# Attention with four heads in row tiles of 32, in a decoder layer on one core

## What was changed

A head takes 32 rows (high part and raw value, transposed) instead of 64 with three blocks of 16. One transpose takes four heads, so that head a of a group lies on partitions 32a to 32a + 31. ScalarE rounds the transposed tile to q_hi or k_hi, and VectorE makes q_lo and k_lo from it. A score is the sum of two products over 32 rows, and four heads are multiplied one after the other, each in its own row tile of 32 and with its own PSUM bank. The causal mask is added in the same way, by 16 bf16 products over 32 rows for each block. A block of m or s fills four banks, two pairs of three; tr, qk, m, s, up and y share these three pairs in the order of PAIR_TURNS. There are 12 blocks of each kind, where there were 48 banks. The row of ones that takes in the maxima comes by a DMA into k_lo. The orders of all engines are new, and the first up turn comes after the last s turn.

```diff
 H, DH = 16, 16
-PAIRS = H // 2
-SLOT = 64
-KROWS = 3 * DH
-SHIFT = SLOT + KROWS
-FILLS = PAIRS // 2 + PAIRS
+ROWS = 32
 G = 4
 NG = H // G
+BLOCKS = 3
...
+PAIR_TURNS = """
+    qk.1 tr.0 tr.1 m.0 m.1 m.2 tr.2 tr.3 s.0 m.3 s.1 m.4 s.2 m.5 tr.4 tr.5 m.6 s.3 m.7 s.4 m.8 s.5 s.6 s.7 s.8 tr.6
+    m.9 tr.7 m.10 m.11 s.9 s.10 s.11 up.0 up.1 up.2 up.3 y.0 up.4 up.5 up.6 up.7 up.8 up.9 up.10 up.11 up.12 up.13
+    up.14 up.15 up.16 up.17 up.18 up.19 up.20 up.21 up.22 up.23 up.24 up.25 up.26 up.27
+""".split()
...
-        causal_b = sb("causal_b", [P, P], BF16)
+        later_q = sb("later_q", [P, 4, P], BF16)
+        later_k = sb("later_k", [P, 4, P], BF16)
+        ones = sb("ones", [4, S])
+        minus_lo = sb("minus_lo", [P, 1])
...
-        rot = sa("rot", [P, 2, 2 * H, DH])
-        stk = sa("stk", [P, 2, 2 * H, SLOT], F32R)
-
-        q_t = sa("q_t", [P, 2, PAIRS, 2, S], F32R)
-        k_t = sa("k_t", [P, 2, PAIRS, S], F32R)
+        stk = sa("stk", [P, 2, 2 * H, 2 * DH])
+        sa("gap", [P, 1536])
+
+        both_t = sa("both_t", [P, 2, 4, NG, S], F32R)
+        q_lo, q_hi, k_hi, k_lo = [both_t[:, :, i] for i in range(4)]
+        prob = sa("prob", [P, 2, 4, 512])
         negm = sa("negm", [P, NT, H])
-        negm_t = sa("negm_t", [H, 2, NT, P], F32R)
+        negm_t = sa("negm_t", [4, 2, 2, S], F32R)
         v_st = sa("v_st", [P, 2, NT, H, 3, VP], BF16)
-        prob = sa("prob", [P, 2, 3, 512])
...
-        prob_lo = sa("prob_lo", [P, 2, 3, 512], FP16)
+        prob_hi = sa("prob_hi", [P, BLOCKS, 4, 512], FP16)
...
+        def pairs_of(turn):
+
+            name, n = turn.split(".")
+            if name == "up":
+                return [int(n) % 2]
+            if name == "y":
+                return [2]
+            taken = sum({"m": 2, "s": 2, "tr": 1, "qk": 1}.get(t.split(".")[0], 0) for t in PAIR_TURNS[:PAIR_TURNS.index(turn)])
+            return [(taken + i) % 3 for i in range(2 if name in ("m", "s") else 1)]
...
+                elif part == "one":
+
+                    sp.wait_ge(s["sm_max"], 2 * BLOCKS * (b + 1))
+                    sp.dma_start(k_lo[0:P:ROWS, b % 2].bitcast(F32), ones[:, None, :].broadcast_to([4, NG, S]))\
+                        .then_inc(s["ones_ok"], 16)
...
                     eng.wait_ge(s["rope_ok"], n + 1)
                     if n >= 2:
-                        eng.wait_ge(s["stk_hi"], 2 * (n - 1))
-                        eng.wait_ge(s["stk_lo"], n - 1)
-                    eng.tensor_tensor(rot[:, n % 2].rearrange("p g (a i) -> p a g i", a=2), rope_c[:], rope_s[:],
+                        eng.wait_ge(s["st_ps"], 2 * (n - 1))
+                    eng.tensor_tensor(stk[:, n % 2, :, DH:2 * DH].rearrange("p g (a i) -> p a g i", a=2), rope_c[:], rope_s[:],
                                       ALU.add)\
                         .then_inc(s["rot_ok"], 1)
-                elif part == "sh":
-
-                    n = b
-                    eng.wait_ge(s["stk_hi"], 2 * n + 1)
-                    eng.tensor_tensor(stk[:, n % 2, 0:H, DH:2 * DH], rot[:, n % 2, 0:H, :], stk[:, n % 2, 0:H, 0:DH].bitcast(F32),
-                                      ALU.subtract)
-                    eng.wait_ge(s["stk_hi"], 2 * n + 2)
-                    eng.tensor_tensor(stk[:, n % 2, H:2 * H, 2 * DH:3 * DH], rot[:, n % 2, H:2 * H, :],
-                                      stk[:, n % 2, H:2 * H, 0:DH].bitcast(F32), ALU.subtract).then_inc(s["stk_lo"], 1)
-                elif part == "tr" and b == 7:
+                elif part == "ma":
                     eng.wait_ge(s["mask_in"], 16)
                     eng.tensor_scalar(mask_add[:], mask_u8[:], -1.0, -NEG, ALU.add, ALU.mult).then_inc(s["mask_ok"], 1)
                 elif part == "h":
 
                     eng.wait_ge(s["p_hi"], b + 1)
-                    eng.tensor_tensor(prob_lo[:, b % 2], prob[:, b % 2], prob_hi[:, b % 2], ALU.subtract)\
-                        .then_inc(s["p_lo"], 1)
+                    block, cols = b // 2, slice(S * (b % 2), S * (b % 2 + 1))
+                    eng.tensor_tensor(prob_lo[:, block % BLOCKS, :, cols], prob[:, block % 2, :, cols],
+                                      prob_hi[:, block % BLOCKS, :, cols], ALU.subtract).then_inc(s["p_lo"], 1)
...
                 elif part == "sh":
 
                     n = b
                     act.wait_ge(s["rot_ok"], n + 1)
-                    if n >= 2:
-                        act.wait_ge(s["st_ps"], 4 * (n - 1))
-                    blocks = stk[:, n % 2, :, 0:KROWS].rearrange("p h (a d) -> p h a d", a=3)
-                    both = rot[:, n % 2, :, None, :].broadcast_to([P, 2 * H, 2, DH])
-                    act.copy(blocks[:, 0:H, 0::2], both[:, 0:H]).then_inc(s["stk_hi"], 1)
-                    act.copy(blocks[:, H:2 * H, 0:2], both[:, H:2 * H]).then_inc(s["stk_hi"], 1)
+                    act.copy(stk[:, n % 2, :, 0:DH].bitcast(F32R), stk[:, n % 2, :, DH:2 * DH]).then_inc(s["stk_ok"], 1)
                 elif part == "tr":
-                    n, c = divmod(b, 4)
-                    if n // NT >= 2 and n % NT == 0:
-                        act.wait_ge(s["s_ps"], 3 * NG * (n // NT - 1))
+
+                    n, c = divmod(b, 2)
+                    if n // NT >= 2 and n % NT == 0 and c == 0:
+                        act.wait_ge(s["s_ps"], BLOCKS * (n // NT - 1))
                     act.wait_ge(s["st_ps"], b + 1)
                     tok = slice(n % NT * P, (n % NT + 1) * P)
-                    pairs = slice(4 * c, 4 * c + 4)
-                    st = ps_st[c][:].rearrange("p (j q) -> p j q", j=4)
-                    act.copy(q_t[0:SLOT, n // NT % 2, pairs, 0, tok], st[0:SLOT])
-                    act.copy(q_t[SLOT:SHIFT, n // NT % 2, pairs, 1, tok], st[SLOT:SHIFT]).then_inc(s["qt_ok"], 1)
+                    act.copy((k_hi if c else q_hi)[:, n // NT % 2, :, tok],
+                             banks_of(f"tr.{n}")[c].rearrange("p (j q) -> p j q", j=NG)).then_inc(s["hi_ok"], 1)
...
                 elif part == "s":
-                    g, i = divmod(b, 3)
                     act.wait_ge(s["s_ps"], b + 1)
-                    if g >= 2:
-
-                        act.wait_ge(s["p_lo"], g - 1)
-                    act.activation(prob[:, g % 2, i, :], ps_s[b % 2][:], ACT.Exp, scale=DH ** -0.5)\
-                        .then_inc(s["p_exp"], 1)
+                    if b >= 2:
+
+                        act.wait_ge(s["p_lo"], 2 * (b - 1))
+                    for i, pair in enumerate(pairs_of(f"s.{b}")):
+                        act.activation(prob[:, b % 2, 2 * i:2 * i + 2], pairs[:, 2 * pair:2 * pair + 2], ACT.Exp,
+                                       scale=DH ** -0.5)\
+                            .then_inc(s["p_exp"], 1)
                 elif part == "h":
 
-                    act.wait_ge(s["p_exp"], 3 * b + 3)
-                    if b >= 2:
-                        act.wait_ge(s["o_ps"], b - 1)
-                    act.copy(prob_hi[:, b % 2], prob[:, b % 2]).then_inc(s["p_hi"], 1)
+                    block, cols = b // 2, slice(S * (b % 2), S * (b % 2 + 1))
+                    batch, i = divmod(block, BLOCKS)
...
+                    if batch:
...
             def maxima(n):
 
-                f = n % FILLS
-                bk = (ps_s if n < PAIRS // 2 else ps_st)[n % 2]
+                batch, i = divmod(n, BLOCKS)
                 dve.wait_ge(s["sm_ps"], n + 1)
-                if f < PAIRS // 2:
-                    maxes = negm[:, 0, 4 * f:4 * f + 4]
-                else:
-                    maxes = negm[:, 1, 2 * (f - PAIRS // 2):2 * (f - PAIRS // 2) + 2]
-                dve.tensor_reduce(maxes, bk[:].rearrange("p (r k) -> p r k", r=maxes.shape[-1]), AX.X, ALU.max,
-                                  negate=True).then_inc(s["sm_max"], 1)
-
-            dve.memset(stk[:, :, :, KROWS:SLOT].bitcast(F32), 0.0)
+                if batch and i == 0:
+                    dve.wait_ge(s["mt_ps"], 2 * batch)
+                t, j0, j1 = ((0, 0, NG), (1, 0, 2), (1, 2, NG))[i]
+                heads = negm[:, t, 4 * j0:4 * j1].rearrange("p (j a) -> p a j", a=4)
+                for i, pair in enumerate(pairs_of(f"m.{n}")):
+                    dve.tensor_reduce(heads[:, 2 * i:2 * i + 2],
...
                 elif part == "kt":
-                    n, c = divmod(b, 4)
-                    if n // NT >= 2 and n % NT == 0:
-                        dve.wait_ge(s["s_ps"], 3 * NG * (n // NT - 1))
-                    dve.wait_ge(s["st_ps"], b + 1)
+                    n, c = divmod(b, 2)
+                    if b == 0:
+                        dve.wait_ge(s["mask_tables"], 8)
+                    dve.wait_ge(s["hi_ok"], b + 1)
                     tok = slice(n % NT * P, (n % NT + 1) * P)
-                    dve.tensor_copy(k_t[:, n // NT % 2, 4 * (c - 2):4 * (c - 2) + 4, tok],
-                                    ps_st[c % 2][:].rearrange("p (j q) -> p j q", j=4)).then_inc(s["kt_ok"], 1)
```

(235 more changed lines are left out.)

235 lines of the change are left out of this document (105 added, 130 removed).

## The program it belongs to

```python
def _L0_attn_ref(x, Wqkv, Wo):
    ...
    q = _rope(q, cos, sin)
    k = _rope(k, cos, sin)
    scores = jnp.einsum('bhqd,bhkd->bhqk', q, k) / math.sqrt(D)
    causal = jnp.tril(jnp.ones((S, S), dtype=bool))
    scores = jnp.where(causal, scores, -jnp.inf)
    attn = jax.nn.softmax(scores, axis=-1)
    op = jnp.einsum('bhqk,bhkd->bhqd', attn, v)
    op = op.transpose(0, 2, 1, 3).reshape(B, S, E)
    return op @ Wo
...
x = x + _L0_attn_ref(_layernorm(x, axis=-1), L0_attn_Wqkv, L0_attn_Wo)
x = x + _L0_xattn_ref(_layernorm(x, axis=-1), ctx_2048, mask_BxS2_bk0)
x = x + _L0_ffn_ref(_layernorm(x, axis=-1), L0_ffn_gate_w, L0_ffn_w1, L0_ffn_w2, L0_ffn_w3, L0_ffn_sw1, L0_ffn_sw2, L0_ffn_sw3)
```

## Where the time went without the edit

| | before |
|---|---|
| median of 3 runs | 268.82 us (268.64 to 269.19) |
| the profiled execution | 269.07 us, span 267.3 us |
| PE busy | 256.1 us (96%), 1766 matmuls |
| weight loads (PEld) busy | 204.0 us (76%) |
| VectorE, ScalarE, GpSimd busy | 163.0, 171.5, 121.2 us |
| chain of waits by engine | PE 76%, ScalarE 8%, issue 6%, VectorE 5%, DMA 3%, GpSimd 2% |
| granted TensorE clock | 0.998 |

### Its profile

One profiled execution on the slowest core, in us unless ns is written; L12 is line 12 of the kernel. 1 busy time (PEld: TensorE's weight loads), 2 busy tenths in 40 slices (PEclk: granted clock), 3 DMA queues, 4 the chain that ended last, 5 costly groups with the idle time before them and its releaser, 6 DMA issues.

```text
span 267.3 us, 4780 instructions
## 1 busy us (share of the span) xinstructions
PE 256.1 (96%) x1766; PEld 204.0 (76%) x1766; DVE 163.0 (61%) x337; ACT 171.5 (64%) x288; POOL 121.2 (45%) x131
## 2 busy tenths in 40 slices
PE   7989989989999999999999999989999999999994
PEld 2457757868867878767788888878888887989884
DVE  3479975866868656766462765554644664654653
ACT  7389588989976999999988363268334452232220
POOL 4473754997868839696669066342120000000000
PEclk9999999999999999999999999999999999999999
DMA  7892000000002008000308700000000008700002
GB/s 250 308 405 83 1 2 2 1 6 0 2 0 78 5 0 276 5 4 0 83 2 239 193 0 1 2 0 4 0 0 0 2 32 266 216 0 0 2 1 78
DMA packets 11574, 17.07 MB, mean 64 GB/s; under 512 B 1616, under 2 KB 7952, under 8 KB 11552
## 3 DMA queue, kind: packets, MB, share of 16 engines
q1 hardware_dynamic: 11552, 16.77, 19.7%
HBM read 15.62 MB, written 1.08 MB: 62 GB/s over the span
## 4 chain that ended last, share of the span: by engine, by line
PE 76%; ACT 8%; issue 6%; DVE 5%; DMA 3%; POOL 2%; DVEq 0%; ACTq 0%; POOLq 0%
PE bank L783 25%; PE bank L894 12%; PE bank L796 11%; PE bank L947 4%; PE bank L837 4%; PE bank L790 3%; PE bank L861 3%; PE bank L904 3%; PE bank L823 2%; PE bank L816 2%; PE bank L841 2%; ACT q_t L511 2%; DMA comb_b<-comb_dram 1%; ACT q_t L510 1%; PE bank L818 1%
## 5 line engine op out<-in xcount | busy, mean ns | idle before, releaser
L409 POOL TENSOR_TENSOR prob_lo<-prob,prob_hi 128x1536 f16<-128x1536 f32 x16 | 50.3, 3147 | 8.7 <-ACT prob_hi L532 8.7
L783 PE MATMUL bank<-x_hi,w_hi 128*128 128x512 f32 x112 | 45.4, 406 | 0.3 <-DVE h_c L751 0.2
L783 PE MATMUL bank<-x_hi,w_lo 128*128 128x512 f32 x112 | 44.2, 395 | 0.0
L783 PE MATMUL bank<-x_lo,w_hi 128*128 128x512 f32 x112 | 44.1, 393 | 0.0
L765 DVE TENSOR_TENSOR h_lo<-h_c,h_hi 128x512 fp32r<-128x512 f32 x28 | 20.9, 751 | 27.2 <-ACT h_hi L575 27.2
L609 DVE TENSOR_REDUCE negm<-bank 128x2 f32<-128x512 f32 (+1 forms) x48 | 31.5, 684 | 5.1 <-PE bank L818 3.0
L894 PE MATMUL bank<-w_hi,h_hi 128*128 128x256 f32 x112 | 32.7, 292 | 0.5 <-DVE h_lo L765 0.5
L569 ACT ACTIVATE h_s<-bank 128x512 f32<-128x512 f32 x28 | 16.5, 595 | 24.8 <-PE bank L783 24.8
L575 ACT CAST h_hi<-h_c 128x512 fp32r<-128x512 f32 x28 | 17.2, 618 | 23.0 <-PE bank L894 14.1
L894 PE MATMUL bank<-w_lo,h_hi 128*128 128x256 f32 x112 | 31.7, 283 | 0.0
L894 PE MATMUL bank<-w_hi,h_lo 128*128 128x256 f32 x112 | 31.7, 283 | 0.0
(11 more groups left out here) (123 smaller groups left out, 538.7 us busy)
## 6 DMA issues: line engine op xcount, KB each, us to landing
w_raw<-w SPq DMA_DIRECT2D x3, 1792.0 KB, 8.6
comb_b<-comb_dram SPq DMA_DIRECT2D x8, 256.0 KB, 5.2
res<-x SPq DMA_DIRECT2D x4, 256.0 KB, 7.0
ctxt_s<-ctx_t SPq DMA_DIRECT2D x4, 256.0 KB, 6.5
ctx_s<-ctx SPq DMA_DIRECT2D x4, 256.0 KB, 6.6
out<-res SPq DMA_DIRECT2D x8, 128.0 KB, 3.1
comb_b<-comb_dram SPq DMA_DIRECT2D x4, 224.0 KB, 4.7
wqkv_s<-wqkv SPq DMA_DIRECT2D x1, 768.0 KB, 4.4
```

The costliest lines, as they stand in the source:

```text
L409: eng.tensor_tensor(prob_lo[:, b % 2], prob[:, b % 2], prob_hi[:, b % 2], ALU.subtract)\
L783: ins = pe.matmul(dst, a(k), c(k), start=(k == 0 and i == 0), stop=(k == kt - 1 and i == 2))
```

## Timing with the edit

Slower: a run takes 6.2% more time than it did.

The changed kernel takes 285.85 us (median of 4 runs, 283.93 to 287.31) against 269.0 us in the same job: a ratio of 1.0623, 95% interval 1.0547 to 1.0699, slower by 17 us.

The account below looks back on a forecast made before the run. The prediction took TensorE to bound the kernel (76% of the chain of waits). A 25 us saving, less 8.4 us for emptying the array, left about 17 us net: 252 us, range 243 to 278.

Parts of the forecast that it names:

- The work of TensorE: Attention's transposes, products and masks over four sequences: 55 us before, 30 us after if four tiles overlap well, saving 25 us.
- The way to the other side: Fp32 products stay 0.10 us apart, tile loads being serial: 512 cost 51 us, about 284 us in all; slower given 0.32.
- The 0.0255 us: Closest spacing in the trace before, taken for bf16-weight products; applied to tiled products and masks, giving 13.1 and 9.8 us.
- What comes back: At 24 blocks, changes between whole array and tiles empty the array twice each, 0.275 less 0.10 us a time: 8.4 us.
- That TensorE's saving comes off the time: Whole kernel: TensorE's 25 us saving, less what comes back, shortens the run by about 17 us net.
- TensorE's 76% of the chain of waits: Kernel before: 76% of the chain of waits is TensorE's own, so TensorE bounds it; attention is a stream of small matmuls.
- the forecast gain: Whole kernel: about 17 us net off the time, to 252 us; faster given 0.65.

## Afterwards

### Why the prediction was wrong

The forecast was 252 us (243 to 278), 17 us faster; the kernel became 17 us slower, 285.85 us.

**The work of TensorE: right in its size.** The forecast took 55 us of transposes, products and masks down to 30 us. By their pieces of the chain after the change, at full clock, they take 31 us: products over 32 rows are 0.033 us (128 columns) or 0.047 us (256 columns) apart, where products over 112 rows were 0.10 and 0.12 us apart. The Trainium skill, TensorEngine Tiling (Array Packing), Key Properties, states that different tiles load weights and multiply in parallel; the trace agrees by these spacings. The way to the other side that the forecast named, loads that go one after the other, didn't come about, though its time of 284 us happens to lie near. The 0.0255 us from which the forecast worked was read as the spacing of products with bf16 weights; these were the products of the values, whose weights are fp16.

**What comes back: mis-sized, and of another kind.** The forecast gave 8.4 us back for emptying the array at changes between tiles and whole array. After a block, 24 products of the values took 0.73 us where they take 0.61 us elsewhere without a wait, a difference of 0.12 us. On the way in, a block's first product started 0.11 us after the last product of the values, which otherwise follow each other by 0.0255 us. With 24 blocks the two make an estimated 3 and 2 us, and the 2 are already within the 31. What else came back, waits and a lower clock, had no term in the forecast.

**That TensorE's saving comes off the time: wrong, and this is the step that failed.** It rested on TensorE's 76% of the chain of waits before. Once its work shrank, TensorE was no longer what ended a step in attention. Its idle time over the run rose from 11.2 to 41.3 us (span less busy time), and the first expert product came at 138.5 us, not at 118.5. (Some 4 of these 20 us are score and value products that came behind it before.) The forecast had no term for the new orders or the clock.

**Main cause of the 17 us: waits of TensorE in attention, and the half clock that they bring.** Each part below is what its repair gained, and together they make up all of it; that TensorE's smaller work saved nothing besides is taken up further down:

- 6.0 us: in the new order a load of 1792 KB of expert weights is issued 0.5 us ahead of 16 KB of ones, a row that the scores of the fourth sequence need. TensorE stood still for 5.06 us. With that load issued behind the ones and the last maxima the kernel took 279.88 us. The repair has a price of its own, as the last paragraph of this part shows.
- about 3 us: VectorE waits for the input of the third sequence ahead of the first rotation, and GpSimd builds mask tables ahead of the first normalisation, so that the rotation starts at 14.8, not at 11.1 us. With this order mended too the kernel took 276.81 us. Alone it was worth 2.5 us, within the spread of the runs.
- about 8 us: the clock. With 52 idle products (products on a tile of zeros) in the waits and both orders mended the kernel took 268.87 us, a ratio of 1.0012 (0.9994 to 1.003) to the kernel before. With idle products alone it took 277.72 us, 8.1 us less than the change. The new orders had dropped seven idle products that the kernel before ran in its waits (26 before, 19 after); no run put back these seven alone, so how much of the 8 us is theirs stays open.

How the third part arises is seen in windows of 5 us of the changed kernel (from:to, length, busy of PE, PEld, VectorE, ScalarE, GpSimd, clock, DMA share, GB/s):

```profile
45.00:50.00 5.00, 2.99 (x80) 2.57 (x80) 1.82 (x2) 3.72 (x5) 5.00 (x3) 0.61 0.01 3
50.00:55.00 5.00, 3.18 (x66) 2.77 (x67) 1.84 (x3) 3.41 (x4) 4.44 (x3) 0.50 0.00 0
...
125.00:130.00 5.00, 0.59 (x9) 0.62 (x13) 0.25 (x1) 0.00 (x0) 4.43 (x5) 0.80 1.01 328
130.00:135.00 5.00, 3.83 (x79) 3.45 (x76) 0.00 (x0) 3.84 (x5) 0.16 (x1) 0.50 0.02 5
135.00:140.00 5.00, 4.44 (x63) 3.77 (x62) 1.25 (x3) 3.74 (x6) 1.97 (x1) 0.50 0.00 0
```

Where blocks of maxima and scores alternate (45 to 55 us), TensorE is busy for 3 of 5 us: it fills four banks of six, and the next block needs a pair that it has only just filled. The granted clock falls to 0.50, that is from 2.4 to 1.2 GHz. It falls again behind the wait for the ones, and then the first 12 expert products take 4.42 us; at full clock, before the change, they took 2.99:

```profile
118.57 2.99 PE bank L783 x12
```

**Where the forecast gain went: settled in part.** Even with the three parts taken away the kernel is level with the one before, although its transposes, products and masks take TensorE 24 us less. In the first 118 us it is then busy for 101 us, of which some 11 us are idle products. The chain of waits of that kernel from 20 to 127 us begins its list of lines with VectorE's maxima, at 13.5%:

```profile
by line: DVE negm L659 13.5%; PE pairs L874 10.1%; PE ps_tail L846 9.0%; PE ps_first L846 8.7%; DMA w_raw<-w 7.2%; issue 6.5%; PE ps_first L912 3.9%; PE pairs L953 2.8%; DVE o_sum L722 2.5%; PE pairs L865 2.2%; DMA both_t<-ones 2.1%; PE ps_
...
114.54 7.69 DMA w_raw<-w
```

With maxima over a quarter of the keys, which took VectorE's reductions from 28.1 to 9.0 us, and 12 idle products fewer, the kernel took 266.91 us, 2.0 us less, at a somewhat lower clock; one execution at an equal clock took 264.92 us, 4 us less. The Trainium skill, TensorEngine Tiling (Array Packing), PSUM Bottleneck, warns that tiling speeds up TensorE but not the emptying of PSUM; the run agrees, to the amount of 2 to 4 us. The load of 1792 KB that was moved behind the ones now stands in the chain itself, with 7.69 us: ScalarE waits for it, and TensorE stops 2.2 us among the first expert products for GpSimd, whose turn came late behind that. The trace suggests that the rest lies in the steps of the tail and of the first stages of each sequence, which pass from engine to engine; no run took these or the load apart, so this stays open.

### What to carry to other kernels

A share of the chain of waits tells which engine ends the steps now; it doesn't tell how far one may shorten that engine's work before others end them, so a saving is to be checked against the next engine, stage by stage. A change that gives TensorE less to do can lower its granted clock and so cost time in the products that are left. When orders are rewritten, look for small transfers issued behind large loads, for engines that wait for an input which nothing needs yet, and for idle products that the old orders held and the new ones drop.

### What the runs showed of the hardware

- 16 bf16 products over 32 rows in four row tiles went through in 0.13 us (64 columns), 0.008 us apart; the closest spacing in the kernel before, over 128 rows, was 0.0255 us.
- About 11 us of products that compute nothing, put in TensorE's waits, took the mean granted clock from 0.938 to 0.993 and 7.9 us off the time.
- A DMA of 16 KB issued 0.5 us behind one of 1792 KB let its reader start 7.7 us after its own issue; issued ahead of it, 2.6 us.
